# Keeping half-made key/value products of three tile pairs from the load phase in an eight-core GroupNorm and linear-attention kernel

## The edit

- The first-half products of pairs 3 to 5 (6 of 12 each) are made in the load phase into two PSUM banks, tile by tile; ScalarE copies each tile into the pair's own SBUF buffer, and GpSimd adds the table there. In phase 1 TensorE makes only the 6 second-half products of these pairs, and VectorE adds what is kept instead of the table.
- EARLY goes from 13 to 9, with groups 3 and 7 on GpSimd instead of 3, 7 and 11. The later groups are normalised in phase 1, 4 tiles per group for the first 16 groups instead of 3, then 3.
- Six table buffers instead of 3, laid out with the value table of both rows behind each other, so that a load writes one run per partition. They also take the first six reloads of phase 2.
- The second half of the image is loaded in smaller pieces.
- In the last group of phase 2, the output table of the last two tiles is added by a product on TensorE, the statistics read PSUM, and the last store is in two pieces.

```diff
 KVR = 6
-TABR = 3
+TABR = 6
...
 LQ = 8
-EARLY = 13
+EARLY = 9
 LATE = 3
-POOL_EARLY = (3, 7, 11)
-FIRST_PART = (28, 26)
+POOL_EARLY = (3, 7)
+FRONT = range(3, 6)
+FIRST_PART = (28, 24)
...
-    sizes = [[4] * 7 + [2, 1, 1], [4] * 5 + [2] * 5 + [1, 1]]
+    sizes = [[4] * 7 + [2, 1, 1], [4] * 3 + [2] * 9 + [1, 1]]
...
 NRE = 7
+TAB_HOMES = tuple(range(PAIRS - TABR, PAIRS))
+KV_HOMES = tuple(p for p in range(PAIRS - KVR, PAIRS) if p % KVR >= 2)[:NRE - TABR]
...
-        kvtab = [sb(f"kvtab{i}", [P, 2, 2 * C]) for i in range(TABR)]
+        kvtab = [sb(f"kvtab{i}", [P, 2 * 2 * C]) for i in range(TABR)]
...
         wc = flat(kv[1])[:, 0:CH * KV].rearrange("p (c d) -> p c d", c=CH)
-        setup = flat(kvtab[1])[:, 0:NSETUP]
+        setup = kvtab[1][:, 0:NSETUP]
...
         wout = [flat(t)[:, 0:CH * GPIX].rearrange("p (c t) -> p c t", c=CH) for t in kv[0:2]]
-        first_again = [flat(t).rearrange("p (c t) -> p c t", c=CH)
-                       for t in (kvtab[1], kvtab[2], kvtab[0], kv[4], kv[5], kv[2], kv[3])]
+        first_again = [t.rearrange("p (c t) -> p c t", c=CH)
+                       for t in [kvtab[p % TABR][:] for p in TAB_HOMES] + [flat(kv[p % KVR]) for p in KV_HOMES]]
...
+        def in_psum(g, t):
...
+            return g == GROUPS - 1 and t >= GTILES // 2
...
+        def halves_of(a):
...
+            return a.rearrange("p t (a h) d -> p t a h d", a=2)
...
+        def table(p):
...
+            return kvtab[p % TABR][:, 0:4 * KN].rearrange("p (a t h d) -> p t a h d", a=2, t=2, d=NR)
...
+        front_ps = [ps[:, 5, 0:KV], ps[:, 4, 0:KV]]
...
-            tiles = [(EARLY + k // GTILES, k % GTILES) for k in range(LATE * g, LATE * (g + 1))]
+            first, end = (LATE * n + min(n, GROUPS // 2) for n in (g, g + 1))
+            tiles = [(EARLY + k // GTILES, k % GTILES) for k in range(first, end)]
...
         x_group = x.rearrange("b (c p) (k r) w -> k p (b c) (r w)", p=P, k=GROUPS)
-        vrow_pair = vrow_dram.rearrange("(k r) c -> k r c", r=2)
+        vrow_pair = vrow_dram.rearrange("(k r) c -> k (r c)", r=2)
...
                     sp.wait_ge(kv_evac, p - TABR + 1)
-                sp.dma_start(kvtab[p % TABR][:, :, KN:KV], vrow_pair[p].unsqueeze(0).broadcast_to([P, 2, KN])
+                sp.dma_start(kvtab[p % TABR][:, 2 * KN:4 * KN], vrow_pair[p].unsqueeze(0).broadcast_to([P, 2 * KN])
...
                     if g < TABR:
-                        sp.wait_ge(kv_evac, PAIRS - TABR + g + 1)
+                        sp.wait_ge(kv_evac, TAB_HOMES[g] + 1)
                     else:
-                        sp.wait_ge(scored, (59, 60, 63, 64)[g - TABR])
+                        sp.wait_ge(scored, KV_HOMES[g - TABR] + 1)
...
             store_half(last - 2, 1)
-            for b in range(2):
-                px = slice(b * GPIX // 2, (b + 1) * GPIX // 2)
-                sp.wait_ge(last_ready, CH + CH * (b + 1))
-                sp.dma_start(y_group[last][:, :, px], x_again(last)[:, :, px]).then_inc(last_stored, 16)
+            half = GPIX // 2
+            sp.wait_ge(last_ready, 2 * CH)
+            sp.dma_start(y_group[last][:, :, 0:half], x_again(last)[:, :, 0:half]).then_inc(last_stored, 16)
+            for c in range(CH):
+                sp.wait_ge(last_ready, 2 * CH + c + 1)
+                sp.dma_start(y_group[last][:, c, half:GPIX], x_again(last)[:, c, half:GPIX]).then_inc(last_stored, 16)
...
             sp.wait_ge(stored[1], (GROUPS // 2 - 2) * 16)
-            sp.wait_ge(last_stored, (2 * CH + 2) * 16)
+            sp.wait_ge(last_stored, (3 * CH + 1) * 16)
...
                 dve.wait_ge(kv_proj, p + 1)
-                dve.wait_ge(tab_loaded[p % TABR], (p // TABR + 1) * 16)
+                if p in FRONT:
+                    dve.wait_ge(half_tabled, p - FRONT[0] + 1)
+                else:
+                    dve.wait_ge(tab_loaded[p % TABR], (p // TABR + 1) * 16)
...
                     dve.wait_ge(scored, p - KVR + 1)
-                dve.tensor_tensor(kept_places(kv[q][:]), heads(kv_ps[p % KVPS]),
-                                  heads(kvtab[p % TABR][:, :, 0:KV]), ALU.add).then_inc(kv_evac, 1)
+                added = halves_of(kept_places(kv[q][:])) if p in FRONT else table(p)
+                dve.tensor_tensor(halves_of(kept_places(kv[q][:])), halves_of(heads(kv_ps[p % KVPS])), added, ALU.add).then_inc(kv_evac, 1)
...
                     dve.wait_ge(scored, p - KVR + 1)
-                dve.tensor_tensor(kept_places(kv[q][:, t:t + 1, :]), heads(kv_ps[p % KVPS][:, t:t + 1, :]),
-                                  heads(kvtab[p % TABR][:, t:t + 1, 0:KV]), ALU.add).then_inc(done, 1)
+                dve.tensor_tensor(halves_of(kept_places(kv[q][:, t:t + 1, :]))[:, 0], halves_of(heads(kv_ps[p % KVPS][:, t:t + 1, :]))[:, 0],
+                                  table(p)[:, t], ALU.add).then_inc(done, 1)
...
-                def add(b):
-                    two = slice(2 * b, 2 * b + 2)
-                    dve.wait_ge(o_ready, 2 * g + b + 1)
+                def add():
+                    two = slice(0, 2)
+                    dve.wait_ge(o_ready, 2 * g + 1)
...
                 def variance(b):
-                    dve.wait_ge(o_added, 2 * g + b + 1)
+                    if b == 0:
+                        dve.wait_ge(o_added, 2 * g + 1)
+                    else:
+                        dve.wait_ge(o_ready, 2 * g + 2)
                     for t in (2 * b, 2 * b + 1):
-                        ins = dve.bn_stats(obn[:, i, t, :], z[i][:, t, :])
+                        ins = dve.bn_stats(obn[:, i, t, :], z[i][:, t, :] if b == 0 else o_ps[i][:, t, :])
...
-                add(0)
+                add()
                 variance(0)
-                add(1)
...
             for t in kvtab:
-                ins = act.copy(t[:, :, 0:KN], kadd[:].unsqueeze(1).broadcast_to([P, 2, KN]))
+                ins = act.copy(t[:, 0:2 * KN].rearrange("p (t d) -> p t d", t=2), kadd[:].unsqueeze(1).broadcast_to([P, 2, KN]))
...
                     for t in (2 * b, 2 * b + 1):
-                        ins = act.activation(z[i][:, t, :], z[i][:, t, :], ACT.Copy, scale=orstd[:, i, t:t + 1])
+                        ins = act.activation(z[i][:, t, :], z[i][:, t, :] if b == 0 else o_ps[i][:, t, :], ACT.Copy,
+                                             scale=orstd[:, i, t:t + 1])
...
                 high_first(g)
+                for n in range(2 * (g - 6), 2 * (g - 5)) if g >= 6 else []:
+                    act.wait_ge(half_proj, n + 1)
+                    act.copy(kept_places(kv[FRONT[n // 2]][:, n % 2:n % 2 + 1, :]), heads(front_ps[n % 2].unsqueeze(1))
+                             ).then_inc(half_copied, 1)
...
                     early_normalise(g + 3)
+            def add_table(p):
+                pool.wait_ge(half_copied, 2 * (p - FRONT[0] + 1))
+                pool.wait_ge(tab_loaded[p % TABR], (p // TABR + 1) * 16)
+                halves = halves_of(kept_places(kv[p % KVR][:]))
+                pool.tensor_tensor(halves, halves, table(p), ALU.add).then_inc(half_tabled, 1)
...
+            add_table(FRONT[0])
...
             low_second(2)
+            for p in FRONT[1:]:
+                add_table(p)
...
-            def project(p, t, c, low_follows=False):
...
-                g, out = p // 2, kv_ps[p % KVPS][:, t, :]
+            def project(p, t, c, low_follows=False, into=None):
...
+                g, out = p // 2, kv_ps[p % KVPS][:, t, :] if into is None else into
                 px = slice((2 * (p % 2) + t) * W, (2 * (p % 2) + t + 1) * W)
-                pe.matmul(out, hi(c, g)[:, px], wkv_hi[:, c, :], start=c == 0, stop=False)
+                pe.matmul(out, hi(c, g)[:, px], wkv_hi[:, c, :], start=c == 0 or p in FRONT, stop=False)
...
                     pe.wait_ge(lo1_first, 1)
-                return pe.matmul(out, lo(c, g)[:, px], wkv_hi[:, c, :], start=False, stop=c == CH - 1)
+                return pe.matmul(out, lo(c, g)[:, px], wkv_hi[:, c, :], start=False, stop=c == CH - 1 or p in FRONT)
...
                 for t in range(2):
-                    for c in range(CH):
+                    for c in range(CH) if p not in FRONT else [1]:
...
                         pe.matmul(out, hi(c, g)[:, px], m_lo[:, c, :], start=False, stop=False)
-                        mm = pe.matmul(out, lo(c, g)[:, px], m_hi[:, c, :], start=False, stop=c == CH - 1)
+                        mm = pe.matmul(out, lo(c, g)[:, px], m_hi[:, c, :], start=False,
+                                       stop=c == CH - 1 and not in_psum(g, t))
+                    if in_psum(g, t):
+                        mm = pe.matmul(out, ident, otab, start=False, stop=True)
...
+            for n in range(2 * len(FRONT)):
+                p, t = FRONT[n // 2], n % 2
+                if n % 4 == 0 or n == 2:
+                    wait_first_half(pe, p // 2)
+                if n >= 2:
+                    pe.wait_ge(half_copied, n - 1)
```

(8 more changed lines are left out.)

## The computation

```python
# x: 8 x 256 x 128 x 128 f32; one image per core; n = 128*128 pixels, 8 heads of 32
x_n   = group_norm(x, groups=32)                 # mean and variance over 8 channels x all pixels
xs    = x_n as (n, 256);  qk_in = xs + pos       # sine position embedding
q, k  = qk_in @ Wq.T + bq, qk_in @ Wk.T + bk
v     = xs @ Wv.T + bv
k, v  = layer_norm(k, per head), layer_norm(v, per head)
S     = k.T @ v / n                              # one 32x32 matrix per head, over all pixels
out   = layer_norm(2 * (q @ S), over 256 channels)
y     = x + out
```

## The kernel as it stood

| what | value |
|---|---|
| time, median of 3 runs | 379.19 us (379.17 to 379.88) |
| profiled execution: time, span of its slowest core | 378.9 us, 376.8 us |
| spans of the 8 cores | 374.0 to 376.8 us |
| busy in the span: PE, DVE, ACT, POOL | 331.3 us (88%), 313.1 us (83%), 293.0 us (78%), 243.7 us (65%) |
| chain that ended last: PE, ACT, DMA, DVE, issue | 51%, 24%, 14%, 5%, 4% |
| L1132, L1133, L1136, the products of phase 1, 256 each | 96.4, 95.9, 95.9 us busy |
| L530, DVE, empties PSUM and adds the table | x63, mean 1189 ns |
| L552, DVE, sums the squares | x63, mean 1131 ns |
| L1023, POOL, f32 addition of 1024 elements per partition | x22, mean 2356 ns |
| L627, DVE, adds the output table to two tiles | x62, mean 681 ns |
| table load, 248 KB | x64, 4.7 us to landing |

### Profiler output for the unedited kernel

The page is one execution under the profiler, slowest core; times in us unless marked ns, Lnnn a source line. Parts: engine busy times, 40 slices in busy tenths (PEclk is TensorE's granted clock), DMA queues, the critical chain, the costliest instruction groups (busy, mean ns, idle before and its releaser), DMA issues.

```text
span 376.8 us, 10010 instructions; the slowest of 8 cores (374.0 to 376.8 us)
## 1 busy us (share of the span) xinstructions
PE 331.3 (88%) x3960; PEld 215.1 (57%) x3960; DVE 313.1 (83%) x706; ACT 293.0 (78%) x586; POOL 243.7 (65%) x269
## 2 busy tenths in 40 slices
PE   1602369999999999999999999979999999999993
PEld 2601122454545545545455454548999999999982
DVE  0789888999898888988989889966889889888885
ACT  1034896999998989989899767433899999999994
POOL 1534487488777877878688765620367666766794
PEclk9955587999999999999999999999999999999999
DMA  7999995343444444444444444586499999999646
GB/s 220 317 330 340 334 313 158 77 107 90 97 86 90 88 92 93 85 88 95 88 90 86 93 95 83 119 210 211 136 269 277 278 318 302 318 280 308 231 169 224
DMA packets 38814, 68.61 MB, mean 182 GB/s; under 512 B 2512, under 2 KB 19408, under 8 KB 37232
## 3 DMA queue, kind: packets, MB, share of 16 engines
q1 hardware_dynamic: 38720, 67.85, 65.6%
q0 software_dynamic: 48, 0.13, 0.1%
HBM read 51.06 MB, written 16.90 MB: 180 GB/s over the span
## 4 chain that ended last, share of the span: by engine, by line
PE 51%; ACT 24%; DMA 14%; DVE 5%; issue 4%; POOL 0%; SPq 0%; DVEq 0%; ACTq 0%; POOLq 0%
PE ps L1132 15%; PE ps L1136 14%; PE ps L1133 14%; DMA x_image<-x_dram 14%; ACT sq L893 11%; ACT kv L916 11%; PE ps L1164 6%; ACT ostd L890 2%; DVE orstd L640 2%; PE ps L1117 1%; DVE stats L438 1%; PE ps L1267 1%; DVE obn L632 1%; DVE sq L627 1%; ACT sq L906 0%
## 5 line engine op out<-in xcount | busy, mean ns | idle before, releaser
L1132 PE MATMUL ps<-wkv_hi,x_image 128*128 128x496 f16 x256 | 96.4, 376 | 6.4 <-POOL x_image L1001 6.1
L1133 PE MATMUL ps<-wkv_lo,x_image 128*128 128x496 f16 x256 | 95.9, 375 | 0.0
L1136 PE MATMUL ps<-wkv_hi,x_image 128*128 128x496 f16 x256 | 95.9, 374 | 0.0
L530 DVE TENSOR_TENSOR kv<-ps,kvtab 128x992 f32<-128x992 f32 x63 | 74.8, 1189 | 21.4 <-PE ps L1136 21.0
L824 ACT ACTIVATE sq<-kv 128x992 f32<-128x992 f32 x63 | 65.0, 1032 | 22.3 <-DVE kv L530 20.9
L552 DVE TENSOR_REDUCE ssum<-sq 128x32 f32<-128x992 f32 x63 | 71.1, 1131 | 0.0
L1017 POOL TENSOR_TENSOR kv<-kv,factor 128x512 f32<-128x512 f32 x63 | 66.0, 1047 | 4.9
L1197 PE MATMUL ps<-sq,x_image 128*128 128x256 f16 x252 | 68.7, 273 | 0.0
L1198 PE MATMUL ps<-sq,x_image 128*128 128x256 f16 x252 | 68.7, 273 | 0.0
L1196 PE MATMUL ps<-sq,x_image 128*128 128x256 f16 x252 | 68.7, 273 | 0.0
L1023 POOL TENSOR_TENSOR x_image<-x_image,kv 128x1024 f32<-128x1024 f32 x22 | 51.8, 2356 | 21.9 <-ACT kv L916 21.5
(11 more groups left out here) (156 smaller groups left out, 476.3 us busy)
## 6 DMA issues: line engine op xcount, KB each, us to landing
x_image<-x_dram SPq DMA_DIRECT2D x31, 512.0 KB, 7.8
kvtab<-vrow_dram SPq DMA_DIRECT2D x64, 248.0 KB, 4.7
x_image<-x_dram SPq DMA_DIRECT2D x12, 1024.0 KB, 19.1
y_dram<-x_image SPq DMA_DIRECT2D x22, 512.0 KB, 6.0
kv<-x_dram SPq DMA_DIRECT2D x4, 512.0 KB, 8.4
y_dram<-kv SPq DMA_DIRECT2D x4, 512.0 KB, 7.5
kvtab<-x_dram SPq DMA_DIRECT2D x3, 512.0 KB, 4.3
y_dram<-kvtab SPq DMA_DIRECT2D x3, 512.0 KB, 5.0
```

Source lines behind the costliest of these rows:

```text
L530: dve.tensor_tensor(kept_places(kv[q][:]), heads(kv_ps[p % KVPS]), heads(kvtab[p % TABR][:, :, 0:KV]), ALU.add).then_inc(kv_evac, 1)
L1132: pe.matmul(out, hi(c, g)[:, px], wkv_hi[:, c, :], start=c == 0, stop=False)
L1133: pe.matmul(out, hi(c, g)[:, px], wkv_lo[:, c, :], start=False, stop=False)
L1136: return pe.matmul(out, lo(c, g)[:, px], wkv_hi[:, c, :], start=False, stop=c == CH - 1)
```

## Expected

The prediction took phase 1, some 180 of the 377 us, to be bound by TensorE. Its terms, 3.8 - 1.5 - 0.5 + 0.2 = 2.0 us saved, gave 377.2 us, range 375.3 to 379.7.

## Timing with the edit

Slower: a run takes 1.6% more time than it did.

| what | before | after |
|---|---|---|
| time, median | 379.18 us (378.73 to 379.88, 4 runs) | 384.88 us (384.81 to 386.03, 4 runs) |
| ratio, 95% interval | | 1.0156 (1.0131 to 1.0181) |
| profiled execution: time, slowest span | 378.9 us, 376.8 us | 384.8 us, 382.4 us |
| busy PE, DVE, ACT, POOL | 331.3, 313.1, 293.0, 243.7 us | 333.8, 314.2, 299.1, 248.5 us |

The account below looks back on a forecast made before the run.

Parts of the forecast that it names:

- That 3.8 us would leave the stage that sets the end: Phase 1, taken as bound by TensorE: 18 products fewer at 0.21 us each save 3.8 us.
- That 1.5 us would go to waits ahead of pair 6, for VectorE: Pairs 3 to 5: TensorE runs ahead, but its three PSUM buffers must wait for VectorE to empty them; 1.5 us off.
- the 1.8 net that was forecast: Phase 1: the 3.8 us of products, less 1.5 for waits ahead of pair 6 and 0.5 for a full ScalarE.
- That the early products use time of TensorE that nothing waits for: Load phase: the 18 products are made while the image is still arriving, in TensorE time that nothing waits for.
- 0.5 us off: First 16 groups of phase 1: ScalarE, as full as TensorE, cannot recover an early delay; 0.5 us off the gain.
- the strongest way to a slower kernel: ScalarE's group 0.3 us over TensorE's 5.7: 16 groups lose 4.8 us, about 380.2 us; slower by over 0.2%: chance 0.15.
- The forecast of its load: ScalarE in phase 1, per 40 us: 7 more normalisations and 2 more casts, some 3.9 us against 4.2 idle.
- The 0.2 us forecast for the finer end: End of the kernel: the 0.68 us table addition leaves VectorE; with the split store worth about 0.2 us.
- a chance of 0.15: Whole kernel: chance of slower by over 0.2%; faster by over 0.2% had 0.71, within 0.2% had 0.14.

## Afterwards

### Why the prediction was wrong

**The main cause.** The time went from 379.2 to 384.9 us. The 18 products taken out of phase 1 gave nothing, because TensorE then stood still for 4.2 us until its other operand of pair 6 was ready, and what came with making them early cost time: the second half's group sums came 2.1 us later behind a queue of clock-keeping products, GpSimd's additions cost 1.2 us beside VectorE and 0.9 us in GpSimd's own queue, and the half clock after the 4.2 us wait cost 1.8 us. With the early products of pairs 3 to 5, their copies and their table additions taken out again, and all other parts of the change left in, the kernel took 0.9986 of the time before (0.9965 to 1.0008); with them 1.0156 (1.0131 to 1.0181). That shows that the loss is theirs; how it divides is read from the traces and from runs that take single parts out.

**That 3.8 us would leave the stage that sets the end.** This is the step that failed. The forecast took phase 1 to be bound by TensorE all through. The size was right, 18 products at 0.21 us, but TensorE alone did not set the pace at the start of phase 1. With them gone it reached pair 6 early and stood still for 4.2 us, until GpSimd had finished the low part of the second half of group 3 (the four rows of pixels that pairs 6 and 7 use). The chain behind it is ScalarE's and GpSimd's: ScalarE normalises and casts, then GpSimd makes the low part. The trace of before shows how little room there was. GpSimd and TensorE of the kernel before, core 2:

```profile
74.35 1.16 POOL L1005 TENSOR_TENSOR x_image<-u,x_image 128x512 f16<-128x512 f32 x1 [0.58 <-ACT x_image L817]
```

```profile
76.62 0.37 PE L1132 MATMUL ps<-wkv_hi,x_image 128*128 128x496 f16 x1
```

The operand was ready at 75.51 us and pair 6 started at 76.62: on core 2, of 3.8 us at most 1.1 could be had, unless the operand also came sooner. PE's row without a gap said that PE never waited; it did not say by how much the others were ahead of it. The fourth late tile and the earlier cast of a late group put 0.9 us more ahead of that operand on ScalarE (from its first squares to the cast: 5.24 us before, 6.14 after). So little was left of the 1.1 us: with the early products, their copies and additions taken out and the other parts of the change kept, the operand was ready only 0.13 to 0.39 us before pair 6 started, on all eight cores. And with only GpSimd's additions taken out, pair 6 began 9.36 us after the first emptying, where the kernel before has 9.41 with the 18 products in between: making those products early had gained nothing.

**That 1.5 us would go to waits ahead of pair 6, for VectorE.** The forecast had TensorE wait there for VectorE to empty PSUM. The wait was 4.2 us and for another engine. VectorE was next in line, though: when group 3's operand was prepared one group earlier, the additions left out and the queue of clock-keeping products cut from 21 to 6, TensorE waited about 1.1 us for VectorE's emptying ahead of pair 6, and again 1.0 us ahead of pair 8, until the operand of group 4 was ready. That run took 0.9954 of the time before (0.9928 to 0.9979), against 0.9986 without early products; the steps of the traces put the gain of the 3.8 us at about 1.2, not the 1.8 net that was forecast, and the two ratios, whose intervals overlap, cannot tell it from nothing.

**That the early products use time of TensorE that nothing waits for.** This was wrong too. TensorE took its instructions in program order, and behind the early tiles stood 21 products that keep the clock up, meant to be spread over the load. They were held until the last tile was copied (59.8 us on core 2), ran one after the other for 6.15 us, at a granted clock of 0.50 until 62 us, and held up the second half's group sums: VectorE was at the variances made from them 3.15 us after the statistics instead of 1.07 (means over the cores). With 6 instead of 21 it was 1.35 us, and the time 1.0095 of before instead of 1.0156. Products of 496 columns are 0.41 us apart in the rows at the half clock and 0.21 us at the full one. The Trainium skill, "TensorE: Matmul & The Clock Gate", section "Wait — 56ns, not 53.3ns?", states that the start-to-start time of back-to-back products is their columns divided by 1.2 GHz in the one state and by 2.4 GHz, plus about 2.5 ns, in the other, so about twice as long at 1.2 GHz; this trace agrees.

**What was not priced: the additions on GpSimd.** There are three of 2.1 us each at the fullest moment, and they cost in two places. On core 2 the first ran from 67.88 to 70.11 us, once its table was loaded, and the second of VectorE's two normalisations (0.41 us alone) took 2.19 us and ended 0.16 us after it; the mean step from the first product to the first emptying grew by 1.2 us. It grew by 1.5 to 1.9 us on six cores and not on the other two: on core 0 the addition (64.81 to 66.91 us) was over before the normalisations, and on core 1 it had held up a small instruction ahead of them. With the additions left out the step was 1.89 us on average, and the time 1.0057 of before. The second place is GpSimd's queue: it came to the low part of group 3 at 81.37 us, 1.04 us after ScalarE's cast had ended, and with the additions left out pair 6 began 0.9 us sooner behind the first emptying. The Trainium skill, "SBUF — State Buffer", section "SBUF: two separate sides", states that VectorE and GpSimd share a pair of ports under an exclusive lock, which is held for a whole instruction by whichever starts first, a GpSimd instruction or a VectorE instruction that uses the pair (in a two-port mode, or with two inputs in SBUF); the 2194 ns of the one instruction, ending with GpSimd's, fit it. Which mode that instruction ran in, no run shows.

**What was not priced: the clock after the wait.** After the 4.2 us without work, TensorE's granted clock was 0.50 (1.2 GHz) from 82 to 86 us on core 2, and on every other core for some microseconds behind this wait. The stretch from pair 6 to the last product took 1.8 us more than before (1.4 to 2.5 on the single cores). The rows of core 2 account for its share: eight products and one set of score products behind the wait took 4.35 us (82.63 to 86.98), where the kernel before took 2.47 us for the same at the full clock (76.62 to 79.09). With group 3 prepared earlier, the additions out and the short queue, the waits there were 1.1 and 1.0 us and the clock was 1.00 on all cores. No run changes the clock alone.

**ScalarE at the limit.** The forecast took 0.5 us off because ScalarE would be as full as TensorE, and named as the strongest way to a slower kernel that ScalarE would set the pace for 16 groups. It did not: with 39.83 of 40 us busy, the kernel without the early products has the same 168.55 us from pair 6 to the last product as the kernel before. The forecast of its load (3.9 us more in 40) was close, with 35.82 going to 39.49 us. Where ScalarE did matter is at single operands, as with pair 6 above. The 0.2 us forecast for the finer end did not show either. That the kernel became slower was given a chance of 0.15, but for another reason than the one that made it so.

The sum of the steps of after minus before, in us: 0.7 (statistics later, cause open), 2.1 (queue), -0.3 (fewer early groups, below), 1.2 (overlap of VectorE and GpSimd), 0.9 (the additions in GpSimd's queue ahead of pair 6), 1.8 (clock), -0.5 (within what cores of one kernel differ by): 5.9, against 5.7 measured.

### What to carry to other kernels

An engine that is busy without a gap sets the pace only as long as its operands are ahead of it: before taking work off it, read for the first place after the removed work when each operand is ready and when the engine starts. The difference is all that can be gained there, unless the operand comes sooner too. Fill-in work put into an idle stretch of an engine that works in program order can hold up everything behind it, so look at what stands after it in the program and who waits for that. And work handed to a neighbour at the start of a stage costs most there: place it where that neighbour is idle, and not across an operation of VectorE that others wait for. In this case that overlap was a matter of when a load landed, so it hit some cores and spared others.

### What the runs showed of the hardware

A VectorE tensor_scalar on f32 in SBUF, 128x256, which takes 0.41 us alone, took 2.19 us beside a GpSimd addition of 992 elements per partition and ended 0.16 us after it; the addition itself took 2.23 us there and 2.1 us elsewhere.

The kernel before shows the same on all eight cores with a far smaller instruction, one element per partition, which takes 0.16 us alone: beside GpSimd's splits of early groups it took 0.26 to 0.99 us and ended 0.01 to 0.02 us after the last of them. VectorE and GpSimd, core 2:

```profile
63.58 0.68 DVE L480 SCALAR_TENSOR_TENSOR gshift<-gmean,grstd 128x1 f32<-128x1 f32 x1
```

```profile
59.76 4.49 POOL L1001 TENSOR_TENSOR x_image<-u,x_image 128x512 f16<-128x512 f32 x4
```

With nine early groups GpSimd is done earlier, and the instruction took 0.16 us on seven cores (1.25 on core 1, beside the addition). The mean falls by 0.35 us, which is the -0.3 in the sum above.

In the kernel after, the granted clock was 0.50 behind a wait of 4.2 us and also from 56.5 us on, between early tiles with 1.2 and 1.6 us of idle time between them. With group 3 prepared earlier, the additions left out and the short queue, waits of 1.1 us ahead of pair 6 and 1.0 us ahead of pair 8 left it at 1.00 on all eight cores. But with group 3 prepared earlier and the additions kept, three waits of 1.1, 0.9 and 0.7 to 0.9 us within 5 us went with 0.50 on six of eight cores and with 1.00 on two. So the length of a single wait did not decide it here.
